# Edge attention of a fused graph network: the first two row groups are prepared before the first units

### What does this kernel compute?

```python
h = jnp.maximum(_layernorm(x, axis=-1), 0.0)
x = x + _L1_gnn_ref(h, W_lin, W_val, a, W_out, adj, src, dst)

def _L1_gnn_ref(H, W_lin, W_val, a, W_out, A0, src, dst):
    Xq = (H @ W_lin.T).reshape(bt, n, h, dh)
    Xv = (H @ W_val.T).reshape(bt, n, h, dh)
    Qs = Xq[:, src]
    Kt = Xq[:, dst]
    e = jnp.einsum('behd,hd->beh', jax.nn.leaky_relu(Qs + Kt, LRELU_SLOPE), a)
    e = e + jnp.log(A0[src, dst] + EPS)[None, :, None]
    ...
    ex = jnp.exp(e_t - m[src])
    denom = jax.ops.segment_sum(ex, src, num_segments=n)
    attn = ex / denom[src]
    ...
    return Y @ W_out.T
```

### What does the change do?

Group 1's transposition back, its sum, statistics, normalisation, transposition, halves and linear term are all issued ahead of group 0's units, in between group 0's projection. Group 0's linear term is made in pZ[1] and group 1's in pT as before, so turn_back of group 1 waits for group 0's sum in place of group 0's linear term. Group 0's units then take the order of all other groups, and group 2 is prepared as every later group is. The one-hot columns and the cuts (edge_cuts, split from edge_rows) go into group 0's units, and ScalarE's logarithm stands between group 1's halves and its linear term.

```diff
--- before.py
+++ after.py
@@ -979,6 +979,10 @@
 
         halves = (slice(0, NODES), slice(NODES, P))
 
+        def lin_bank(m, part):
+
+            return (pT if m else pZ[1])[:, part, :]
+
         def bank(m, t):
 
             return pE if m == 0 and t % 2 else pU
@@ -1101,7 +1105,10 @@
                 def turn_back(q, m):
 
                     pe.wait_ge(landed[m % 2], 32 * (NJ // 2 * q + m // 2 + 1))
-                    wait(pe, sem["lin_done"], NJ * q + m)
+                    if m == 1:
+                        pe.wait_ge(sem["x1_done"], 1)
+                    else:
+                        wait(pe, sem["lin_done"], NJ * q + m)
                     if m == 3:
                         wait(pe, sem["x2_done"], NH * q - 1)
                     for t in range(GT):
@@ -1125,7 +1132,7 @@
                     G = NJ * q + m
                     pe.wait_ge(sem["h_hi"], G + 1)
                     pe.wait_ge(sem["h_lo"], G + 1)
-                    strips = [pT[s * SLOTS:(s + 1) * SLOTS, 0, :] for s in range(2 * KD)]
+                    strips = [lin_bank(m, 0)[s * SLOTS:(s + 1) * SLOTS, :] for s in range(2 * KD)]
                     for i, rows in enumerate((hT_hi[m % 2], hT_lo[m % 2])):
                         for k in range(KD):
                             last = nc.tensor.matmul(strips[KD * i + k], tab["wl"][:, k, :], f32(rows[:, k, :]), start=True, stop=True)
@@ -1134,7 +1141,7 @@
                 def turn_linear(q, m):
                     pe.wait_ge(sem["lin_row"], NJ * q + m + 1)
                     for t in range(GT):
-                        last = nc.tensor.matmul(pT[:, 1, HEADS * t:HEADS * (t + 1)], lin_row[:, t * P:(t + 1) * P], tab["strip"][:, :],
+                        last = nc.tensor.matmul(lin_bank(m, 1)[:, HEADS * t:HEADS * (t + 1)], lin_row[:, t * P:(t + 1) * P], tab["strip"][:, :],
                                                 start=True, stop=True)
                     last.then_inc(sem["lin_t"], 1)
 
@@ -1246,12 +1253,7 @@
                     n = m + 2
                     for i in range(GG):
                         gather(q, m, i)
-                        if m == 0:
-                            if i == 0:
-                                turn(q, 1)
-                            if i == 1:
-                                linear(q, 1)
-                        elif n < end:
+                        if n < end:
                             if i == 5:
                                 turn(q, n)
                             if m == NJ and i == GG - 1:
@@ -1265,14 +1267,7 @@
                             score(q, m - 1, GG // 2 - 1)
                             if m == NJ:
                                 add_linear(q)
-                        if m == 0:
-                            if i == 2:
-                                turn_linear(q, 1)
-                            if i == 3:
-                                turn_back(q, 2)
-                            if i == GG - 1:
-                                turn(q, 2)
-                        elif n < end:
+                        if n < end:
                             if i == 0:
                                 turn_back(q, n)
                             if i == 6:
@@ -1331,24 +1326,26 @@
                 turn_back(0, 0)
                 sort_rows()
                 scale_row()
+                turn_back(0, 1)
                 turn_rows()
                 choose()
+                pe.wait_ge(sem["x1_done"], 2)
                 turn(0, 0)
                 weigh()
+                pe.wait_ge(tables.rows, COLS_KEPT)
                 linear(0, 0)
                 project(0, 0, 0)
+                turn(0, 1)
                 turn_linear(0, 0)
                 pe.wait_ge(tables.made, HAT)
                 project(0, 0, 1)
-                turn_back(0, 1)
+                linear(0, 1)
                 project(0, 0, 2)
                 project(0, 0, 3)
+                turn_linear(0, 1)
                 pe.wait_ge(tables.made, WEIGHT)
-                pe.wait_ge(tables.rows, COLS_KEPT)
                 group(0, 0)
-                linear(0, 2)
                 score(0, 0, GG // 2 - 1)
-                turn_linear(0, 2)
                 for q in range(NQ):
                     body(q, last=q == NQ - 1)
 
@@ -1360,7 +1357,7 @@
 
                 def copy_linear(q, m):
                     act.wait_ge(sem["lin_mm"], NJ * q + m + 1)
-                    nc.scalar.activation(lin_row, pT[:, 0, :], ACT.Copy).then_inc(sem["lin_row"], 1)
+                    nc.scalar.activation(lin_row, lin_bank(m, 0), ACT.Copy).then_inc(sem["lin_row"], 1)
 
                 def split_hi(q, m, t):
                     act.wait_ge(sem["u_mm"], QT * q + GT * m + t + 1)
@@ -1387,12 +1384,7 @@
                     n = m + 2
                     for i in range(GG):
                         relu(q, m, i)
-                        if m == 0:
-                            if i == 0:
-                                hi_halves(q, 1)
-                            if i == 1:
-                                copy_linear(q, 1)
-                        elif n < end:
+                        if n < end:
                             if i == 5:
                                 hi_halves(q, n)
                             if i == 6:
@@ -1403,9 +1395,6 @@
                             hi_of_attention(q)
                         if m + 1 < end and i % 2:
                             split_hi(q, m + 1, i // 2)
-                        if m == 0 and i == GG - 1:
-                            hi_halves(q, 2)
-                            copy_linear(q, 2)
 
                 def body(q, last=False):
                     for m in range(1, NJ if last else NJ + 1):
@@ -1431,11 +1420,15 @@
                 nc.scalar.activation(tables.s_col[:, :], pZ[1][:, 0, 0:EDGES:P], ACT.Copy).then_inc(tables.rows, 1)
                 nc.scalar.activation(tables.d_col[:, :], pZ[1][:, 1, 0:EDGES:P], ACT.Copy).then_inc(tables.rows, 1)
                 hi_halves(0, 0)
+                copy_linear(0, 0)
+                split_hi(0, 0, 0)
+                hi_halves(0, 1)
+                split_hi(0, 0, 1)
                 act.wait_ge(tables.made, WEIGHT)
                 nc.scalar.activation(tab["log_w"][:, :], weight, ACT.Ln)
-                copy_linear(0, 0)
-                for t in range(GT):
-                    split_hi(0, 0, t)
+                copy_linear(0, 1)
+                split_hi(0, 0, 2)
+                split_hi(0, 0, 3)
                 group(0, 0)
                 body(0)
                 with act.Fori(1, NQ - 1) as q:
@@ -1493,7 +1486,7 @@
                         dve.wait_ge(sem["half_set"], 2)
                     if m == NJ:
                         wait(dve, sem["moved"], 32 * q)
-                    part = pT[:, 1, 0:GT * HEADS].rearrange("p (t k h) -> p k t h", t=GT, k=KD)
+                    part = lin_bank(m, 1)[:, 0:GT * HEADS].rearrange("p (t k h) -> p k t h", t=GT, k=KD)
                     rows = lin_cols(lin, m // NJ)
                     tiles = slice(GT * (m % NJ), GT * (m % NJ) + GT)
                     for i, r in enumerate(halves):
@@ -1550,12 +1543,7 @@
                 def group(q, m, end=2 * NJ):
                     n = m + 2
                     for i in range(GG):
-                        if m == 0:
-                            if i == 0:
-                                lo_halves(q, 1)
-                            if i == 2:
-                                split_lin(q, 1)
-                        elif n < end:
+                        if n < end:
                             if i == 5:
                                 lo_halves(q, n)
                             if i == GG - 1:
@@ -1564,15 +1552,15 @@
                             softmax_step(q, 0)
                         if m == NJ and i == GG - 1:
                             lo_of_attention(q)
-                        if m and n < end and i == 3:
+                        if n < end and i == 3:
                             normalise(q, n)
                         if m + 1 < end and i % 2:
                             split_lo(q, m + 1, i // 2)
-                        if m == 0:
-                            for at, part in ((3, add_x), (4, measure), (4, moments), (6, normalise), (7, lo_halves), (7, split_lin)):
-                                if i == at:
-                                    part(q, 2)
-                        elif n < end:
+                        if m == 0 and i == 2:
+                            one_hot_columns()
+                        if m == 0 and i == 6:
+                            edge_cuts()
+                        if n < end:
                             for at, part in ((0, add_x), (0, measure), (1, moments)):
                                 if i == at:
                                     part(q, n)
@@ -1624,6 +1612,8 @@
                     V.tensor_tensor(picked, pZ[0][0:NODES, 0, :], oh_d[0:NODES, :], ALU.mult).then_inc(tables.made, 1)
```

(13 more changed lines are left out.)

### Where does the old version spend its time?

The page is one execution under the profiler, slowest core; times in us unless marked ns, Lnnn a source line. Parts: engine busy times, 40 slices in busy tenths (PEclk is TensorE's granted clock), DMA queues, the critical chain, the costliest instruction groups (busy, mean ns, idle before and its releaser), DMA issues. The chain is left out here.

```text
span 2087.5 us, 33853 instructions
## 1 busy us (share of the span) xinstructions
PE 1974.2 (95%) x12438; PEld 1636.0 (78%) x12438; DVE 1252.9 (60%) x2627; ACT 999.8 (48%) x1675; POOL 223.9 (11%) x202
## 2 busy tenths in 40 slices
PE   6998999999999999999999799999999889897998
PEld 6997888888899999888887456657575778686997
DVE  7453665454455555654744666666664588886786
ACT  2553564433334433332322464563636246575996
POOL 1000000010110111011011350110100011100100
PEclk9999999999999999999999999999999989998999
DMA  3101001000100000100003221423213122001232
GB/s 117 61 21 41 0 0 41 0 0 0 40 1 0 0 0 0 31 1 41 40 0 117 95 71 51 143 81 113 98 43 125 50 80 64 22 0 51 81 101 91
DMA packets 81486, 99.92 MB, mean 48 GB/s; under 512 B 7408, under 2 KB 73584, under 8 KB 79088
## 3 DMA queue, kind: packets, MB, share of 16 engines
q1 hardware_dynamic: 81392, 98.65, 14.5%
HBM read 61.78 MB, written 33.55 MB: 46 GB/s over the span
## 5 line engine op out<-in xcount | busy, mean ns | idle before, releaser
L675 ACT ACTIVATE b_gate<-b_pG,b_bias 128x512 f32<-128x512 f32 (+1 forms) x504 | 304.2, 633 | 357.1 <-PE b_pG L55 356.4
L53 PE MATMUL b_pG<-b_xshi,b_whi 128*128 128x512 f32 (+1 forms) x1008 | 367.7, 365 | 6.6 <-DVE b_xslo L732 5.8
L55 PE MATMUL b_pG<-b_xshi,b_wlo 128*128 128x512 f32 (+1 forms) x1008 | 366.8, 364 | 0.0
L54 PE MATMUL b_pG<-b_xslo,b_whi 128*128 128x512 f32 (+1 forms) x1008 | 366.8, 364 | 0.0
L728 DVE CAST b_xshi<-HT 128x512 fp32r<-128x512 f32 (+3 forms) x144 | 59.6, 456 | 268.0 <-PE b_pG L55 267.7
L53 PEld LDWEIGHTS b_pG<-b_xshi,b_whi 128*128 128x128 f32 x1008 | 189.7, 188 | 33.9 <-DVE b_xslo L732 6.0
L54 PEld LDWEIGHTS b_pG<-b_xslo,b_whi 128*128 128x128 f32 x1008 | 189.8, 188 | 25.6
L55 PEld LDWEIGHTS b_pG<-b_xshi,b_wlo 128*128 128x128 f32 x1008 | 189.6, 188 | 25.8
L53 PE MATMUL b_pG<-b_hshi,b_whi 128*128 128x512 f32 (+1 forms) x576 | 205.1, 356 | 0.0
L54 PE MATMUL b_pG<-b_hslo,b_whi 128*128 128x512 f32 (+1 forms) x576 | 205.1, 356 | 0.0
L55 PE MATMUL b_pG<-b_hshi,b_wlo 128*128 128x512 f32 (+1 forms) x576 | 205.1, 356 | 0.0
(11 more groups left out here) (344 smaller groups left out, 3976.5 us busy)
## 6 DMA issues: line engine op xcount, KB each, us to landing
a_xt<-in_x SPq DMA_DIRECT2D x16, 512.0 KB, 5.5
h_scratch<-HT SPq DMA_DIRECT2D x4, 2048.0 KB, 7.6
l_x<-in_x SPq DMA_DIRECT2D x16, 512.0 KB, 3.9
l_w<-h_scratch SPq DMA_DIRECT2D x16, 512.0 KB, 5.0
x_scratch<-l_x SPq DMA_DIRECT2D x16, 512.0 KB, 3.1
c_x<-x_scratch SPq DMA_DIRECT2D x32, 256.0 KB, 3.7
x_scratch<-c_x SPq DMA_DIRECT2D x32, 256.0 KB, 2.5
l_x<-x_scratch SPq DMA_DIRECT2D x16, 512.0 KB, 3.8
```

The costliest lines, as they stand in the source:

```text
L53: nc.tensor.matmul(out, w_hi, x_hi, start=first, stop=False)
L54: nc.tensor.matmul(out, w_hi, x_lo, start=False, stop=False)
L55: return nc.tensor.matmul(out, w_lo, x_hi, start=False, stop=last)
L675: nc.scalar.activation(gate[s][:, g, 0:plan.n], pG[s][:, g, 0:plan.n], SIG[g], bias=bias[:, plan.p - 1, 2 * g + s:2 * g + s + 1])\
```

### What were the times without the change?

| | before |
|---|---|
| time, median of 3 runs | 2089.72 us (2087.96 to 2090.39) |
| profiled execution: time, span | 2089.05 us, 2087.5 us |
| TensorE matmul (PE) busy | 1974.2 us, 95% of the span |
| VectorE (DVE) busy | 1252.9 us, 60% |
| ScalarE (ACT) busy | 999.8 us, 48% |
| GpSimd (POOL) busy | 223.9 us, 11% |
| 1150 to 1160 us of the span: PE, DVE busy, granted clock | 7.40 us, 7.07 us, 1.00 |
| 1160 to 1166 us of the span: PE, DVE busy, granted clock | 5.60 us, 4.73 us, 1.00 |
| 1166 to 1177 us of the span: PE, DVE busy, granted clock | 3.46 us, 8.51 us, 0.69 |
| 1185 to 1205 us of the span: PE, DVE busy, granted clock | 16.65 us, 12.94 us, 0.91 |

### What was expected?

TensorE, 95% busy, was taken to set the pace of the edge attention. Group 0's 14 us less, minus about 5 us of longer opening, gave about 9 us net: 2081 us, 2077 to 2085.5 in 8 cases of 10.

### What happened to the run time?

Change in run time: -0.33%.

| | before | after |
|---|---|---|
| time, median of 6 runs | 2089.11 us (2087.96 to 2090.39) | 2083.08 us (2078.80 to 2085.15) |
| ratio, 95% interval | | 0.9967 (0.9955 to 0.9979) |
| profiled execution: time, span | 2089.05, 2087.5 us | 2083.59, 2081.9 us |

What follows compares the result with a forecast made beforehand.

Steps and rivals of the forecast that it cites:

- TensorE stands idle twice in group 0, and the change pays there: Group 0: TensorE waits 5.92 us for group 1's rows, then its halves; at the end it has little but group 2's linear term.
- Group 0 lasts 17.9 us in the regular order, plus 2 to 3: Group 0, first relu to group 1's: about 20.5 us instead of 34.3, with one-hot columns, cuts and VectorE's backlog; 14 less.
- The opening grows by 4 to 6 us: Ahead of the first gather: group 1's sum, lower halves, statistics, transposes and linear term put it 4 to 6 us later.
- The rest of the layer moves as a whole: Behind group 0: the rest only shifts, since GpSimd's pairs keep their place relative to group 1; no size given.
- 14 less 5 is 9 us: Net gain: group 0's 14 us less, minus about 5 us of longer opening, gives about 9 us.
- The rival that the clock is the gain: Rival in the gap-filling experiment, group 0: mostly clock; filled gaps shorten it by 6 us or more, 2080 to 2084 us; no chance given.
- The other side that I named: Opening: VectorE's queue delays choosing and weighing edges, growing it by 14 to 17 us, to 2090 to 2092 us; slower: 0.04.

### Why was the prediction right?

The main cause: in the kernel before, TensorE waited in group 0's first units 5.92 us for group 1's normalised rows and 1.61 us for its halves, which were only then being made; made ahead of the units, they are there. TensorE's idle time in group 0 fell from 10.5 to 1.9 us and the group from 34.28 to 20.33 us; the opening (from the layer's first transposes to the first unit's relu) grew from 23.06 to 28.06 us; and group 4's first relu comes 8.4 us earlier after the layer's first transposes. With group 1 made ahead, group 2 left at the end of group 0 as before, and the cuts (two VectorE operations on the edge rows) kept clear of GpSimd's pairs, 6.9 us of the 8.4 were there.

- **"TensorE stands idle twice in group 0, and the change pays there": right, but the two are not alike.** From the first unit's relu to the third's it took 13.46 us before and 5.27 after. The step from the last unit to group 1 fell from 11.00 to 3.75 us, but that gap paid little by itself. With group 2 back at the end and the cuts at unit 2, that step was 5.8 us longer and the steps before it 3.7 us shorter than after the change, and by group 4 the kernel was 1.4 us behind, as much as group 2's lower clock cost in that run. Where the cuts stood at unit 1 and group 2 in its regular place, so that nothing collided either, group 0 took 21.52 us for 22.45: 0.9 us are group 2's regular place. A gap at the end of a group that is filled with the next group's own chain is mostly work moved.
- **"Group 0 lasts 17.9 us in the regular order, plus 2 to 3": right**, 20.33 us, though the cuts then showed their price in group 1, as told below.
- **"The opening grows by 4 to 6 us": right**, 5.0 us, but mostly as moved work: the matmuls were busy 4.4 us longer there (24 more of them, and a granted clock of 0.85 for 0.90), and TensorE's idle time grew by 0.6 us. Group 1's sum (1.23 us) stood ahead of the one-hot rows on VectorE, and its statistics ahead of the products of the chosen edges, so that TensorE waited 1.56 us to choose the edges and 1.98 us to weigh them; other waits of the opening shrank or went. What the new places of the cuts and of ScalarE's logarithm did to the opening was not tested by itself.
- **"The rest of the layer moves as a whole": the step that failed, in two sizes.** It was to hold because GpSimd's pairs keep their place before group 1, and they nearly did (they began 8.5 us ahead of its first relu before and 9.9 after); but other work now ran beside them. Group 1 grew from 17.87 to 19.98 us. The forecast had the cuts only among group 0's 2 to 3 us, and before they took 1.1 us; behind the start of GpSimd's pairs they took 6.1 us (2.39 and 3.73) and held back the linear term that the next transposition waits for. With the cuts ahead of the pairs group 1 took 17.7 us. Against that, group 2 was 1.5 us shorter, and this is the clock: TensorE waits some 2.75 us there in either kernel, and the granted clock of the group was 0.93 before and 1.00 after. In the seven other profiled executions, of seven kernels, it was 0.92 or 0.93 and the group took 22.35 to 22.84 us, so these 1.5 us may well be luck of the one execution of after that was profiled.
- **The sum, "14 less 5 is 9 us": right in the stretch** (+5.0 - 13.95 + 2.1 - 1.5 = -8.4 us), in part by luck: the two terms that it had at nothing, +2.1 and -1.5, nearly cancel. Of the 8.4 us, 6.0 are TensorE's idle time (19.1 us of the stretch before, 13.1 after) and 2.4 are the same matmuls, which took less time in all, above all in group 2. The medians differ by 6.0 us, with an interval of 4.4 to 9.4 that holds both numbers. Parts that the change doesn't touch scatter as much: in the eight profiled executions the layer's first transposes lie between 1143.15 and 1145.81 us, and the rest from group 4's first relu takes 824.6 to 829.4 us. The profile of after began the layer 2.15 us later than that of before. So I can't say that anything behind the stretch took 2 us back.
- **The rival that the clock is the gain fell.** With 43 extra matmuls in the gaps of the kernel before, the granted clock of group 0 rose from 0.85 to 1.00, and group 0 fell by 2.4 us of the 14. The clock is not small beside the net gain, though: that kernel was 2.7 us shorter in the stretch, a third of the 8.4, and by the medians 3.8 us faster than before, where the change gave 6.0.
- **The other side that I named**, an opening grown by 14 us or more, did not come.
- **The other banks**, PSUM for group 0's linear term that group 1 doesn't use, cost little in the opening: with that term back in the shared tile it took 28.90 us for 28.06. But by group 4 that run was 3.6 us behind the change, and by the medians it was 3.0 us faster than before, where the change gave 6.0. The 2.7 us beyond the opening are no waits: TensorE's idle time in groups 1 and 2 was as short as after the change, and its matmuls ran at a granted clock of 0.92 for 1.00. Whether that fall of the clock comes with the banks is not shown.

### What carries over to other kernels?

Where a pipeline's first rounds are built by hand, compare the length of the first group with that of a regular one (34.3 against 17.9 us here) and prepare what the first units wait for ahead of them, even at the price of a longer opening. Before counting a gap as a gain, ask whether it is waiting or only another group's work in a row: the first pays, the second moves. And when VectorE's work on SBUF is moved, look at what GpSimd does at that moment; an operation of 0.43 us can take 3.73.

### What did the runs show of the hardware that was not expected?

Some of VectorE's operations that only touch SBUF took turns with GpSimd's long ones, and it mattered who came first. Beside GpSimd's pairs (10.83 us for three, 3.61 each) the cuts took 2.39 and 3.73 us for 0.69 and 0.43. The two normalisations of group 2 took 2.26 us where VectorE came to them in time, 4.03 us where the pairs began 0.25 us after the first of them, and 7.21 us where the pairs had begun 0.36 us ahead. Even 2.26 us is not their length alone: in the opening of after, with nothing of GpSimd's beside them, two such operations took 0.73 us. GpSimd's three pairs grew to 11.28 us in after. VectorE's operations that read PSUM and one SBUF tile ran beside the same pairs at their usual length (the lower halves 1.22 us), and so did the statistics, which read and write SBUF alone (1.06 us for three); a sum of two SBUF tiles of 128x4 took 2.61 us for 0.16. The Trainium skill, "SBUF — State Buffer", section "SBUF: two separate sides", says that a port pair shared by VectorE and GpSimd goes as an exclusive lock to whichever starts first, for its whole instruction, where VectorE's operation has two SBUF inputs or runs in a mode that uses two ports. The rows agree: the two normalisations of 7.21 us are about two pairs long, and the operations named that were not slowed have at most one SBUF input. In which mode an operation ran, no row here shows.

Who came first decided the price: moving 1.1 us of VectorE's work in front of the normalisation cost group 0 6.6 us in one place and 1.2 us in another, one unit earlier.

The same wait need not cost the same clock. TensorE waited 2.76 us in group 2 of after and turned in 1.09 us; with the cuts at unit 1 it waited 2.75 us and took 1.93 us, and the group was 1.1 us longer. Of the eight kernels' profiled executions, only that of after kept a granted clock of 1.00 in this group; the others show 0.92 or 0.93.
